# A transformer block and a linear attention: the first sequences' rotation, reciprocal roots and input norms move between GpSimd, VectorE and ScalarE

**Trace summary.** One profiled execution on the slowest core, in us unless ns is written; L12 is line 12 of the kernel. 1 busy time (PEld: TensorE's weight loads), 2 busy tenths in 40 slices (PEclk: granted clock), 3 DMA queues, 4 the chain that ended last, 5 costly groups with the idle time before them and its releaser, 6 DMA issues.

```text
span 233.4 us, 5859 instructions
## 1 busy us (share of the span) xinstructions
PE 192.2 (82%) x1986; PEld 146.9 (63%) x1986; DVE 165.7 (71%) x492; ACT 125.1 (54%) x326; POOL 149.6 (64%) x370
## 2 busy tenths in 40 slices
PE   3578585999999999899887898699996799997742
PEld 3335344777777777676666586578885577785531
DVE  4897669469797979994785251857889478799632
ACT  2355522367777777773455655343441166886640
POOL 8858845847969787958872440235712368999972
PEclk9997955599999999999999999999999999999975
DMA  6870000000000000000000000000000000000111
GB/s 130 241 248 20 0 0 3 1 3 0 3 3 3 4 1 4 3 0 3 3 0 4 4 0 3 0 0 1 3 0 0 3 0 3 0 22 27 45 39 51
DMA packets 9914, 5.12 MB, mean 22 GB/s; under 512 B 3025, under 2 KB 9758, under 8 KB 9758
## 3 DMA queue, kind: packets, MB, share of 16 engines
q1 hardware_dynamic: 6494, 4.08, 5.8%
q10 hardware_dynamic: 3392, 0.68, 1.4%
HBM read 3.71 MB, written 1.05 MB: 20 GB/s over the span
## 4 chain that ended last, share of the span: by engine, by line
PE 54%; DVE 22%; POOL 13%; issue 6%; ACT 2%; ACTq 1%; POOLq 0%; DVEq 0%
DVE qkpad L1402 9%; PE bank L1671 8%; PE bank L1680 7%; PE bank L1762 7%; PE bank L774 5%; PE bank L764 4%; PE bank L763 4%; PE bank L1739 4%; PE bank L1703 3%; POOL rstd L484 2%; PE bank L749 2%; POOL qx L515 2%; POOL xs L538 2%; PE bank L1650 2%; POOL res L526 2%
## 5 line engine op out<-in xcount | busy, mean ns | idle before, releaser
L1133 ACT ACTIVATE probs<-bank 128x512 f32<-128x512 f32 x64 | 34.8, 595 | 33.0 <-PE bank L1680 33.0
L1402 DVE TENSOR_REDUCE qkpad<-bank 128x4 f32<-128x512 f32 x64 | 41.0, 684 | 13.4 <-PE bank L1671 12.6
L1671 PE MATMUL bank<-kBD,qTs 32*128 32x256 f32 x224 | 33.8, 419 | 7.9 <-DVE qkpad L1402 5.4
L1680 PE MATMUL bank<-qTm,kBD 32*128 32x128 f32 x512 | 39.1, 293 | 1.1 <-ACT probs L1133 1.1
L1680 PEld LDWEIGHTS bank<-qTm,kBD 32*128 32x128 f32 x512 | 32.8, 195 | 2.1 <-ACT probs L1133 1.6
L1671 PEld LDWEIGHTS bank<-kBD,qTs 32*128 32x128 f32 x224 | 21.2, 196 | 13.2 <-DVE qkpad L1402 8.6
L1703 PE MATMUL bank<-ident,qkpad 128*128 128x128 f32 x96 | 17.8, 299 | 2.4 <-DVE x L1447 2.4
L557 ACT ACTIVATE th<-bank 128x256 f32<-128x256 f32 x24 | 9.2, 384 | 18.9 <-PE bank L749 8.8
L1762 PE MATMUL bank<-probs,vpad 128*32 128x128 f32 x512 | 18.4, 285 | 0.3 <-ACT probs L1133 0.3
L482 POOL TENSOR_SCALAR var<-mv 128x2 f32<-128x2 f32 x16 | 3.1, 193 | 24.2 <-DVE mv L658 23.4
L1703 PEld LDWEIGHTS bank<-ident,qkpad 128*128 128x128 f32 x96 | 11.9, 153 | 9.9 <-issue 8.7
(11 more groups left out here) (231 smaller groups left out, 534.0 us busy)
## 6 DMA issues: line engine op xcount, KB each, us to landing
gate<-in_cond_dram SPq DMA_DIRECT2D x1, 1024.0 KB, 4.5
out_dram<-res SPq DMA_DIRECT2D x8, 128.0 KB, 1.8
xin<-in_x_dram ACTq DMA_DIRECT2D x2, 256.0 KB, 5.2
xin<-in_x_dram SPq DMA_DIRECT2D x1, 512.0 KB, 5.1
ada_n<-in_L_cond_ada_w_dram SPq DMA_DIRECT2D x1, 256.0 KB, 5.9
w_n<-in_L_cond_w_dram SPq DMA_DIRECT2D x2, 128.0 KB
qkv_n<-in_L_cond_qkv_w_dram SPq DMA_DIRECT2D x1, 192.0 KB, 3.8
w_n<-in_L_cond_w_dram SPq DMA_DIRECT2D x1, 170.5 KB
```

The lines of the kernel that those rows point to most:

```text
L1133: q.activation(probs[2 * r + i][:, :, :, :].rearrange("p f a t -> p (f a t)"), bank[E_BANK[i]][:, :], ACT.Exp, scale=SCALE).then_inc(s_p, 1)
L1402: q.tensor_reduce(out_, score_bank(b, r, i)[:, :].rearrange("p (f a t) -> p f a t", f=2, a=2), X_AXIS, ALU.max, negate=True).then_inc(s_ma ...
L1671: last = q.matmul(bank[S_BANK[i]][:, f * 2 * T:(f + 1) * 2 * T], qTs[b % 2][rows, f, :], kBD[b % NKB][rows, f, :, :].rearrange("p a t -> p ...
L1680: last = q.matmul(bank[E_BANK[i]][:, (2 * f + k) * T:(2 * f + k + 1) * T], kBD[t % NKB][rows, f, k, :], qTm[t % 2][rows, f, :], start=True ...
```

**Old kernel.**

- time, median of 3 runs: 235.96 us (234.38 to 237.75)
- the profiled execution's own time: 235.16 us
- its span in the profile: 233.4 us
- TensorE busy: 192.2 us, 82%
- VectorE busy: 165.7 us, 71%
- GpSimd busy: 149.6 us, 64%
- ScalarE busy: 125.1 us, 54%
- granted clock, mean: 0.938 of full speed

**Task.**

```python
def _L0_cond_ref(x, c, positions, ...):
    # 16 heads of 8 features, 6 of them rotated
    mod = (c @ ada_w.T + ada_b)[:, None, :]
    sh_msa, sc_msa, g_msa, sh_mlp, sc_mlp, g_mlp = jnp.split(mod, 6, axis=-1)
    h = modulate(rmsnorm(x, norm1_w), sh_msa, sc_msa)
    qkv = (h @ qkv_w.T).reshape(B, N, 3, H, D)
    q, k, v = (qkv[:, :, 0], qkv[:, :, 1], qkv[:, :, 2])
    q = rmsnorm(q, q_norm_w)
    k = rmsnorm(k, k_norm_w)
    q_r, k_r = apply_rope3d(q[..., :ROPE_DIM], k[..., :ROPE_DIM], positions)
    ...
    attn = jax.nn.softmax(jnp.einsum('bnhd,bmhd->bhnm', q, k) * scale, axis=-1)
    o = jnp.einsum('bhnm,bmhd->bnhd', attn, v).reshape(B, N, C)
    x = x + g_msa * (o @ proj_w.T + proj_b)
    h2 = modulate(rmsnorm(x, norm2_w), sh_mlp, sc_mlp)
    return x + g_mlp * (jax.nn.silu(h2 @ w1.T) * (h2 @ w3.T) @ w2.T)
...
x = _L0_cond_ref(x, cond_1024, positions, ...)
x = _L1_cond_ref(x, cond_1024, ...)   # layer norm, softmax of q and of k, linear attention, modulated output
```

**Patch.**

- GpSimd rotates sequences 0 to 2 too and norms sequence 1; VectorE norms only sequence 0, after it has taken the reciprocal root of sequences 0 and 1 itself.
- The root is one Newton step and one step of third order (ten GpSimd instructions, seven on VectorE) in place of three Newton steps (twelve). A constant factor is folded into the query and key weights.
- ScalarE norms the inputs of sequences 4 to 7, copies the keys and queries of sequence 1 apart, and sums the squares of the rows 8 to 15 with eight activations in place of one activation and a reduction on VectorE.
- VectorE's `gates` run in the loop's step 0 instead of ahead of the loop.
- TensorE's ramp is put in another order.

```diff
+FIFTH6, FIVE4, THREE2 = -5.0 / 3.0, 1.25, 1.5
...
 # GpSimd
                 if b == MID_B:
-                    input_rstd(slice(MID_B, B), V_MSREST)
+                    g.wait_ge(pv_a, A_SQUARES)
+                    q.tensor_scalar(ms[:, MID_B:], ms[:, MID_B:], 1.0, EPS0, ALU.mult, ALU.add).then_inc(p_ms, 1)
...
 # rsqrt_of_heads: after one Newton step of four instructions
+                q.tensor_tensor(t_, y_, y_, ALU.mult).then_inc(s_newton, 1)
+                q.tensor_tensor(w_, t_, s_, ALU.mult).then_inc(s_newton, 1)
+                q.tensor_scalar(t_, w_, 1.0, FIFTH6, ALU.mult, ALU.add).then_inc(s_newton, 1)
+                q.tensor_tensor(t_, t_, w_, ALU.mult).then_inc(s_newton, 1)
+                q.tensor_scalar(t_, t_, 1.0, FIVE4, ALU.mult, ALU.add).then_inc(s_newton, 1)
+                q.tensor_tensor(y_, y_, t_, ALU.mult).then_inc(s_newton, 1)
...
-            input_rstd(slice(HEAD_B, MID_B), V_MSMID)
-            rsqrt_of_heads(1)
             g.wait_ge(pv_g, N_ROPE)
             g.wait_ge(rope_v, N_ROPE_V)
+            turned_partner(0)
+            turned_own(0)
+            added(0)
+            input_rstd(slice(HEAD_B, MID_B), V_MSMID)
+            turned_partner(1)
+            turned_own(1)
+            added(1)
+            normed(1)
+            turned_partner(2)
+            turned_own(2)
+            added(2)
+            rsqrt_of_heads(3)
+            normed(2)
             turned_partner(3)
             turned_own(3)
             added(3)
-            rsqrt_of_heads(3)
-            normed(2)
             normed(3)
...
 # ScalarE
+            def square_sums_of_rows():
+                a.wait_ge(ld_x, 16)
+                for b in range(MID_B, B):
+                    q.activation(big[:, b, :], xin[:, b, :], ACT.Square, scale=D ** -0.5, accum_out=ms[:, b:b + 1]).then_inc(pv_a, 1)
+            def input_normed(b):
+                a.wait_ge(p_rstd, 2)
+                a.wait_ge(s_xs, b)
+                a.wait_ge(s_xsT, b - NXS + 1)
+                q.activation(xs[b % NXS][:, :], xin[:, b, :], ACT.Identity, scale=rstd_x[:, b:b + 1]).then_inc(s_xs, 1)
+            def keys_and_queries(b):
+                a.wait_ge(s_tq, b + 1)
+                a.wait_ge(masked, 2)
+                for k in range(2):
+                    q.activation(kBD[b % NKB][:, :, k, :], bank[T_BANK][:, 2 * T:4 * T].rearrange("p (f t) -> p f t", f=2),
+                                 ACT.Identity, scale=pmask[:, k:k + 1])
+                q.activation(qTs[b % 2][:, :, :].rearrange("p f t -> p (f t)"), bank[T_BANK][:, 0:2 * T], ACT.Identity,
+                             scale=rowmask[:, 0:1]).then_inc(s_kq, 1)
...
             values(3)
-            modulated_input(5)
+            input_normed(4)
+            input_normed(5)
+            modulated_input(4)
+            weights(P_W1, bank[P_BANK][:, 0:FC * 128], w1T[:, :], 1.0)
             squares(4)
             queries_keys(4)
             values(4)
-            weights(P_W1, bank[P_BANK][:, 0:FC * 128], w1T[:, :], 1.0)
+            modulated_input(5)
+            keys_and_queries(1)
+            weights(P_W3, bank[P_BANK][:, 0:FC * 128], w3T[:, :], 1.0)
             squares(5)
             queries_keys(5)
             values(5)
-            weights(P_W3, bank[P_BANK][:, 0:FC * 128], w3T[:, :], 1.0)
             silu_input()
+            queries_and_max(0)
+            input_normed(6)
+            input_normed(7)
             weights(P_W2, bank[P_BANK][:, 0:FC * 128], w2T[:, :, :].rearrange("p c f -> p (c f)"), 0.5)
             weights(P_W2, bank[P_BANK][:, FC * 128:FC * 128 + 128], projT[:, :], 1.0)
-            queries_and_max(0)
-            input_squares(slice(MID_B, B), ld_x)
+            square_sums_of_rows()
...
 # VectorE
-            early_turned(0)
             square_sums(0)
+            mean_squares(slice(HEAD_B, MID_B), A_MID, V_MSMID)
+            masks()
             square_sums(1)
             seeds(1)
-            early_turned(1)
-            v.wait_ge(p_rstd, 2)
-            input_normed(4)
-            input_normed(5)
-            early_turned(2)
+            early_rsqrt()
+            early_normed(0)
             square_sums(2)
             square_sums(3)
-            seeds(3)
             other_modulations()
-            square_sums(4)
-            early_normed(0)
-            early_normed(1)
             keys_apart(0)
             queries(0)
-            keys_apart(1)
-            queries(1)
+            seeds(3)
             rowmax(0, 0, 0)
             rowmax(0, 0, 1)
             rowmax(0, 1, 0)
             rowmax(0, 1, 1)
             rowmax(1, 0, 0)
             rowmax(1, 0, 1)
-            square_sums(5)
+            square_sums(4)
+            rowmax(1, 1, 0)
+            rowmax(1, 1, 1)
             keys_apart(2)
             queries(2)
-            rowmax(1, 1, 0)
-            rowmax(1, 1, 1)
+            square_sums(5)
             seeds(5)
-            input_normed(6)
-            mean_squares(slice(MID_B, B), A_SQUARES, V_MSREST)
-            input_normed(7)
-            gates()
...
 # TensorE
+            prepare_modulations()
+            prepare_hidden(w1_n)
             input_turned(4)
-            prepare_modulations()
+            queries_and_keys(0)
+            queries_keys_values(4)
             input_turned(5)
-            queries_keys_values(4)
-            prepare_hidden(w1_n)
-            queries_keys_values(5)
-            queries_and_keys(0)
+            e.wait_ge(s_kq, 1)
+            e.wait_ge(pv_v, V_MODR)
+            early_scores(0, (0, 1))
+            queries_and_keys(1)
             e.wait_ge(pv_a, A_W1)
             prepare_hidden(w3_n)
-            e.wait_ge(s_kq, 1)
-            e.wait_ge(pv_v, V_MODR)
-            e.wait_ge(pv_a, A_ADA)
-            early_scores(0, (0, 1))
-            queries_and_keys(1)
-            e.wait_ge(pv_a, A_W3)
-            prepare_outputs()
+            queries_keys_values(5)
             e.wait_ge(s_kq, 2)
             e.wait_ge(s_max, 2)
             early_scores(1, (0,))
-            e.wait_ge(pv_a, A_DONE)
+            e.wait_ge(pv_a, A_W3)
             queries_and_max(0)
+            e.wait_ge(s_max, 4)
             early_scores(1, (1,))
             queries_and_keys(2)
+            e.wait_ge(s_qTm, 1)
+            prepare_outputs()
```

More of the change, by code:

```diff
@@ L65 @@
 FIRST_ROWS = 7
-HEAD_B, MID_B, TURNED, EARLY = 4, 8, 3, 2
+HEAD_B, MID_B, EARLY = 4, 8, 2
+FIFTH6, FIVE4, THREE2 = -5.0 / 3.0, 1.25, 1.5
 FRONT_B = 6
@@ L179, in dit_then_linear_attention @@
         nt = sb("nt", [128, 2, 2 * H])
+        nw = sb("nw", [128, 2, 2 * H])
+        nt_early = sb("nt_early", [128, 2, 2 * H])
+        nw_early = sb("nw_early", [128, 2, 2 * H])
         three_halves = sb("three_halves", [128, 2, 2 * H])
@@ L265, in dit_then_linear_attention @@
         p_rstd = sem("p_rstd")
+        p_ms = sem("p_ms")
         rope_v = sem("rope_v")
-        h_rot = sem("h_rot")
-        h_ad = sem("h_ad")
+        h_newton = sem("h_newton")
         h_s0 = sem("h_s0")
@@ L371, in dit_then_linear_attention @@
         ld_gate = sem("ld_gate")
-        NEWT, SEED = 12, 3
+        NEWT, SEED, EARLY_NEWT = 10, 3, 7
         N_FIRST, N_SMALL, N_W, N_REST = 16 * 3, 16 * 8, 16 * 5, 16 * 8
@@ L378, in dit_then_linear_attention @@
         N_ROPE, N_ROPE_V = 8, 4
-        H_ROT = 3
         P_COND, P_ADA1, P_MOD, P_QKV, P_ADA, P_MODS, P_PAR, P_W1, P_W3, P_W2, P_BIAS, P_LIN = range(1, 13)
-        A_SQUARE, A_QKV, A_MID, A_SIN, A_ADA, A_W1, A_W3, A_TANH, A_DONE, A_SQUARES, A_OUTW = 1, 2, 3, 4, 5, 6, 7, 8, 10, 11, 12
-        V_COND, V_ADA1, V_MS, V_MOD, V_QKW, V_ANG, V_MSMID, V_MODR, V_MSREST, V_MODS, V_LIN, V_BIAS, V_DONE = (
-            2, 3, 5, 8, 9, 18, 20, 22, 24, 29, 33, 39, 40)
+        A_SQUARE, A_QKV, A_MID, A_SIN, A_ADA, A_W1, A_W3, A_TANH, A_DONE, A_SQUARES, A_OUTW = 1, 2, 3, 4, 5, 6, 7, 8, 10, 18, 19
+        V_COND, V_ADA1, V_MS, V_MOD, V_QKW, V_ANG, V_MSMID, V_MODR, V_MODS, V_LIN, V_BIAS, V_DONE = (
+            2, 3, 5, 8, 9, 18, 20, 22, 27, 31, 37, 38)
         block = ctx.enter_context(nc.Block())
@@ L392, in table @@
             return rope[:, b, 2 * DH * kind:2 * DH * (kind + 1)].rearrange("p (s d) -> p s d", s=2)
-        def early(tile, width):
-            return tile[:, 0:2 * H * width].rearrange("p (h d) -> p h d", d=width)
         def rope_part(eng, q, s, sm):
@@ L987, in input_normed @@
                 if b == MID_B:
-                    input_rstd(slice(MID_B, B), V_MSREST)
+                    g.wait_ge(pv_a, A_SQUARES)
+                    q.tensor_scalar(ms[:, MID_B:], ms[:, MID_B:], 1.0, EPS0, ALU.mult, ALU.add).then_inc(p_ms, 1)
+                    g.wait_ge(p_ms, 1)
+                    q.tensor_tensor(rstd_x[:, MID_B:], ms[:, MID_B:], minus_half[:, 0:B - MID_B], ALU.pow).then_inc(p_rstd, 1)
                     g.wait_ge(p_rstd, 3)
@@ L1009, in turned_own @@
                 g.wait_ge(s_qk, b + 1)
+                if b == 2:
+                    g.wait_ge(h_nm, 1)
```

(98 more changed lines are left out.)

**Estimate beforehand.** The loop's 6.07 us step, TensorE 96% busy, was taken as fixed; only the ramp, a chain through all engines, could move. 4.0 + 3.8 - 1.6 = 6.2 us off 235.96 gives 229.8 us, 8 times in 10 between 226.5 and 234.5.

**Effect.** New time over old: 0.9674, so faster.

The changed kernel takes 226.68 us (median of four runs, 226.09 to 227.53) against 235.17 us for the kernel before, measured beside it. The ratio is 0.9674, with a 95% interval of 0.958 to 0.9768, so it is faster by 3.3%. Ratios leave out slow executions, so they are not exactly the quotients of the medians. The two profiled executions have spans of 233.4 and 225.8 us.

What follows compares the result with a forecast made beforehand.

Steps and rivals of the forecast that it cites:

- The first scores come 4.0 us earlier: Ramp up to sequence 0's score products: with the root on VectorE and TensorE's new order, scores at about 21.0, not 24.97 us.
- A further 3.8 us from there to step 0: Ramp from first scores to the first full step: GpSimd's shorter root lets it start at about 28.7 us; gain 3.8 us.
- Between step 0 and step 1 a loss of 1.6 us: Between the first two full steps: ScalarE's eight row sums outweigh VectorE's relief, at half clock; net loss 1 to 2 us.
- Nothing is lost behind the ramp: Loop from about 50 us on: the step of 6.07 us repeats with TensorE 96% busy; nothing in the change shortens it.
- The strongest way to the other side: GpSimd late on even sequences, ScalarE held, half-clock stretch growing: 238 us; slower by over 2% was given 0.06.

**Why the prediction was right, and which step of it failed.**

The main cause of the measured 3.3%: the ramp reaches the loop's second step (step 1, as steps count from 0) 10.9 us earlier, and about half of this is not shorter work but TensorE's clock. Eight products that nobody reads, added to the old kernel to fill TensorE's waits, took that kernel alone from 235.78 to 231.06 us, and its second step started at 41.79 in place of 46.87 us, at full clock. Of these 5.1 us, 4.4 are behind the first scores, where the waits were filled. The rest came ahead of them: the old kernel has a half-clock stretch at 20.0 to 23.4 us, which that execution did not have, and the changed kernel did not have it either. The other 5.8 us, from there to the changed kernel, are the new order of work: moving the row sums of squares and VectorE's gates is 1.4 us of them, the first root on VectorE up to 2.2 us, and the rest (the new orders on VectorE, ScalarE and TensorE) was not run alone. Then 3.3 us are given back behind the ramp.

The forecast was 229.8 us, 6.2 us off 235.96; measured were 226.68 us, 8.5 us off by the medians. It was in the range, close to its lower end. By its terms:

- *The first scores come 4.0 us earlier, as VectorE takes the first root.* Measured 3.26 us, or 3.63 us counted from the first projection product. That the root's new place counts is shown: with the root put back on GpSimd alone, the first scores came 1.5 us later. But it is not the whole term. About 1.1 us is clock, as the old kernel had its first scores that much sooner in the execution that was at full clock at 20.0 to 23.4 us. And the reading behind the term was wrong: in the old kernel VectorE's first norm (22.12 us) did not wait for GpSimd's root, which ended at 20.84 us. It stood in VectorE's program behind the square sums of sequence 4, and these waited until 21.78 us for ScalarE (first row below). The change moves them behind the norm. The seven instructions of the root on VectorE were forecast at 0.23 us each, 1.6 us, and took 2.97 us (15.90 to 18.87).
- *A further 3.8 us from there to step 0, over GpSimd's root, its norm of sequence 2 and the keys and queries.* Measured 3.47 us (8.04 us in place of 11.51). The size was right, but not by that path. The norm of sequence 2 began at 26.39 us, close to the forecast 26.1; VectorE then was busy with the row maxima of sequence 1 and took the keys only at 28.62 us (rows below). With three Newton steps on GpSimd the norm came 0.8 us later and step 0 did not move. And the old kernel with its waits filled takes 9.87 us here, so 1.64 us of the gain is clock, which the term had not counted.
- *Between step 0 and step 1 a loss of 1.6 us, because ScalarE's row sums hold the first exponentials until about 33 us, and TensorE stays at half clock.* This is the step that failed, in sign: it became a gain of 4.16 us (6.23 us in place of 10.39). The row sums took 0.29 us each, not 0.45, and held the exponentials only until 31.43 us; what TensorE waited for ahead of the second half of step 0, at 32.81 us, were VectorE's row maxima. The clock did not fall at all. The runs split the 4.16 us: 10.39 us before, 7.66 with the waits filled, 6.26 with the sums and gates moved as well, 6.23 after. That is 2.73 us of clock and 1.40 us of VectorE's relief. With the sums and gates put back on VectorE in the changed kernel, TensorE's wait grew from 1.18 to 1.90 us, the clock fell behind it, and the second step came 3.56 us later.
- *Nothing is lost behind the ramp.* This was assumed, as the steady step is the same 6.07 us. In the profiled executions 3.3 us were lost, 1.20 and 1.77 of them on half-clock stretches at 100 and 172 us, and 0.35 between the loop's steps 1 and 2. The cost is shown: from step 10 to step 11 it takes 9.7 us in all five traces that have the first of these stretches, and 8.5 us in the three that don't. Whether the earlier ramp makes these stretches likelier is open, with one trace of each kernel: the changed kernel and the old one with filled waits and moved sums both had the two; the old kernel, the old one with filled waits alone and the changed one with sums and gates put back had neither; the other three had the first and one at about 130 us.
- *The strongest way to the other side: GpSimd late on every even sequence.* It did not come, but it was near. With three Newton steps in place of the third-order form TensorE waited 1.22 and 1.05 us for GpSimd in the first steps, and step 3 came 1.7 us later. So the shorter root is what keeps GpSimd, with the rotations that it took over, off TensorE's path in these steps.

So the total was close by luck in part: a gain of 4.2 us booked as a loss of 1.6 and a loss of 3.3 us not booked partly cancel.

VectorE's square sums of sequence 4 ahead of the first norm, in the trace of before:

```profile
21.78 0.42 DVE L1461 TENSOR_REDUCE nms<-sq 128x32 f32<-128x256 f32 x1 [1.49 <-ACT sq L1167]
```

GpSimd's norm of sequence 2, VectorE's last row maxima of sequence 1, its keys of sequence 2 and the first row maxima of step 0, in the trace of after:

```profile
26.39 0.63 POOL L1065 TENSOR_TENSOR qkpad<-rot,ny 128x256 f32<-128x256 f32 x1
...
27.43 1.28 DVE L1446 TENSOR_REDUCE qkpad<-bank 128x4 f32<-128x512 f32 x2
28.62 0.68 DVE L1475 TENSOR_TENSOR kBD<-bank,pmask 128x512 f32<-128x512 f32 x1
...
31.48 1.28 DVE L1446 TENSOR_REDUCE qkpad<-bank 128x4 f32<-128x512 f32 x2
```

ScalarE's row sums and the exponential that waits behind them, from the timeline of after:

```profile
29.09 0.31 ACT L1234 ACTIVATE res<-xin 128x128 f32<-128x128 f32 x1
...
31.14 0.30 ACT L1234 ACTIVATE res<-xin 128x128 f32<-128x128 f32 x1
...
31.43 1.07 ACT L1153 ACTIVATE probs<-bank 128x512 f32<-128x512 f32 x2
```

On the clock: it fell behind each of the longer waits in the ramp (27.1 to 29.2 us, or 32.4 to 34.8 us once the first was filled), and the ramp of the changed kernel, with no wait above 1.43 us from the first scores on, kept it. The edge is not sharp: in the changed kernel with sums and gates put back, the same wait of 1.43 us was followed by three microseconds at half clock. The Trainium skill, TensorE: Matmul & The Clock Gate, section What's actually happening, says that the gate is set "based on how busy the PE has been recently"; the filled waits agree, with clock 1.00 in place of 0.51 from 30 to 40 us. The same section says that one kernel can measure a different number of slow products from run to run, and the traces agree: with nothing yet changed ahead of it, the stretch at 20 to 23.4 us was at half clock in the old kernel and in two of its variants, and at full clock in the old kernel with eight added products alone.

**What to carry to other kernels.**

Where TensorE waits now and then in a ramp, read the granted clock at 1 us resolution before costing a change: behind waits of 2 us or little more, with further waits following, stretches of 10 and 17 us ran at half clock here. A cheap test is to fill the waits with products that nobody reads; that alone gave 2.4% and told how much of a gain is clock. That an instruction starts after its input came does not say that it waited for it: read what the engine did just before. When an engine takes over work, trace it for several steps into the loop: a root longer by 0.8 us per pair of sequences did not show in the ramp and cost 1.7 us by the loop's step 3.

**What the runs showed of the hardware.**

VectorE's small instructions stretch beside GpSimd's large ones. The first root of the changed kernel on VectorE, and GpSimd in the same time:

```profile
15.90 0.23 DVE L1526 TENSOR_TENSOR nt_early<-ny 128x64 f32<-128x64 f32 x1
16.16 0.23 DVE L1528 SCALAR_TENSOR_TENSOR nt_early<-nt_early,ns 128x64 f32<-128x64 f32 x1
16.42 0.44 DVE L1530 SCALAR_TENSOR_TENSOR ny<-nt_early,ny 128x64 f32<-128x64 f32 x1
...
17.31 0.65 DVE L1534 TENSOR_TENSOR nw_early<-nt_early,ns 128x64 f32<-128x64 f32 x1
18.00 0.61 DVE L1536 SCALAR_TENSOR_TENSOR nt_early<-nw_early 128x64 f32<-128x64 f32 x1
18.65 0.22 DVE L1538 SCALAR_TENSOR_TENSOR ny<-nt_early,ny 128x64 f32<-128x64 f32 x1
```

```profile
17.15 0.73 POOL L1014 TENSOR_TENSOR rot<-qk,rope 128x256 f32<-128x256 f32 x1
17.96 0.57 POOL L1050 TENSOR_TENSOR rot<-rot,partner 128x192 f32<-128x192 f32 x1
```

The instruction at 17.31 ends at 17.96, just behind GpSimd's at 17.88. The one at 18.00 ends at 18.61, behind GpSimd's at 18.53. With GpSimd idle at 18.65 an instruction of the same shape takes 0.22 us. The Trainium skill, SBUF — State Buffer, section Who interferes with whom, states that a VectorE instruction with two inputs in SBUF contends with a GpSimd instruction that reads SBUF; the trace agrees with 0.65 against 0.23 us. So the root moved off GpSimd was slowed by the rotation moved onto it, and took 2.97 us, where GpSimd's ten instructions took 3.74 us (16.98 to 20.72) in the kernel with the root put back.

The second surprise is that unread products on TensorE can shorten a kernel whose TensorE is busy for 82% of the span, by 4.7 us of 235.78 (medians).
